# Splitting the projections between two tiles, moving the weights' rests to VectorE, and splitting the first keys and queries ahead of the attention

**Profiler page.** The page is one execution under the profiler, slowest core; times in us unless marked ns, Lnnn a source line. Parts: engine busy times, 40 slices in busy tenths (PEclk is TensorE's granted clock), DMA queues, the critical chain, the costliest instruction groups (busy, mean ns, idle before and its releaser), DMA issues. The chain is left out here.

```text
span 1613.4 us, 29152 instructions
## 1 busy us (share of the span) xinstructions
PE 1399.8 (87%) x10530; PEld 1028.2 (64%) x10530; DVE 944.8 (59%) x2189; ACT 578.4 (36%) x889; POOL 172.2 (11%) x136
## 2 busy tenths in 40 slices
PE   3898989998679999968998699999699999993587
PEld 1463636464456666647886588887588867772565
DVE  7857574757167777736758533333575934676332
ACT  2110101010267989835332222222343323443332
POOL 4000000000051000033403500000000030101000
PEclk9999999999879999988999799999799999996698
DMA  7869585969140000020041000000300312100101
GB/s 235 296 213 307 197 306 196 312 214 316 60 124 2 2 3 2 2 72 1 1 160 53 1 1 0 1 1 0 84 1 1 94 53 59 35 1 0 53 26 39
DMA packets 87333, 142.16 MB, mean 88 GB/s; under 512 B 21695, under 2 KB 23231, under 8 KB 87212
## 3 DMA queue, kind: packets, MB, share of 16 engines
q1 hardware_dynamic: 82186, 129.06, 24.4%
q10 hardware_dynamic: 5026, 11.46, 2.1%
HBM read 132.24 MB, written 8.24 MB: 87 GB/s over the span
## 5 line engine op out<-in xcount | busy, mean ns | idle before, releaser
L369 PE MATMUL banks<-raw,oh_d 128*64 128x512 f32 (+1 forms) x720 | 193.7, 612 | 19.4 <-DMA raw<-in_edge_attr_dram 19.4
L291 DVE TENSOR_SCALAR oh_s<-iota_s,src_f 128x1250 bf16<-128x1250 f16 x360 | 201.7, 560 | 0.2
L1019 DVE SCALAR_TENSOR_TENSOR er<-er,counts 125x500 f32<-125x500 f32 x200 | 143.2, 759 | 61.0 <-ACT er L1001 59.8
L289 DVE TENSOR_SCALAR oh_d<-iota_s,dst_f 128x64 f32<-128x64 f16 x360 | 95.5, 265 | 128.1 <-PE banks L369 98.5
L364 PEld LDWEIGHTS banks<-oh_s,oh_d 128*64 128x64 bf16 (+1 forms) x1080 | 67.2, 113 | 147.1 <-issue 119.6
L364 PE MATMUL banks<-oh_s,oh_d 128*64 128x418 bf16 (+1 forms) x1080 | 133.8, 353 | 29.7 <-DVE oh_s L291 26.3
L988 ACT ACTIVATE er<-banks,five 125x1000 f32<-125x1000 f32 x100 | 109.0, 1090 | 39.8 <-PE banks L931 38.2
L944 PE MATMUL banks<-er,vs 125*32 125x250 f32 x1600 | 107.4, 386 | 8.4 <-DVE er L1019 8.4
L1001 ACT ACTIVATE er<-er,five 125x1000 f32<-125x1000 f32 x100 | 112.1, 1122 | 0.0
L551 PE MATMUL banks<-moe_v2h,moe_ht 128*125 128x512 f32 x240 | 83.7, 425 | 0.0
L369 PEld LDWEIGHTS banks<-raw,oh_d 128*64 128x64 f32 (+1 forms) x720 | 54.3, 139 | 39.8 <-issue 24.6
(11 more groups left out here) (494 smaller groups left out, 3446.4 us busy)
## 6 DMA issues: line engine op xcount, KB each, us to landing
raw<-in_edge_attr_dram SPq DMA_DIRECT2D x360, 256.0 KB, 5.6
edge_counts<-cst ACTq DMA_DIRECT2D x5, 610.4 KB
counts<-edge_counts SPq DMA_DIRECT2D x5, 610.4 KB
gn_cin<-edge_counts SPq DMA_DIRECT2D x10, 305.2 KB
rows_x<-in_x_dram ACTq DMA_DIRECT2D x10, 250.0 KB
edge_sums<-es ACTq DMA_DIRECT2D x10, 250.0 KB
gn_ein<-edge_sums SPq DMA_DIRECT2D x10, 250.0 KB
out_dram<-rows_z SPq DMA_DIRECT2D x10, 250.0 KB
```

What stands on the lines that cost most here:

```text
L289: dve.tensor_scalar(oh_d[:, c, 0:hi - lo], iota_s[:, t * P + lo:t * P + hi], dst_f[:, ds(g, 1)], None, ALU.is_equal)
L291: dve.tensor_scalar(oh_s[:, c, 0:N], iota_s[:, 0:N], src_f[:, ds(g, 1)], None, ALU.is_equal).then_inc(s_oh[c], 8)
L369: ins = pe.matmul(banks[lo:hi, 4 * s + 3, :], oh_d[:, 2 * j + w, 0:hi - lo], raw[:, NS * half + 2 * j + w, :], start=start, stop=stop, ski ...
L1019: dve.scalar_tensor_tensor(a, a, HI, cnt, ALU.min, ALU.mult).then_inc(s_p, 1)
```

**Old kernel.**

- median of three runs: 1609.95 us (1604.77 to 1611.72)
- the profiled execution: 1615.22 us, span 1613.4 us
- busy in the span: PE 1399.8 us, DVE 944.8 us, ACT 578.4 us, POOL 172.2 us
- edge phase, from the start to TensorE's last transposes: 0 to 430.6 us
- attention, TensorE's first scores: at 446.6 us

**Task.**

```python
xn = _layernorm(x, axis=-1)
Q = (x @ Wq).reshape(N, H, d)   # x is xn here; K and V alike with Wk, Wv; H = 8, d = 64
score = jnp.einsum('ehd,ehd->eh', K[src], Q[dst]) * scale
score = jnp.exp(jnp.clip(score, -5.0, 5.0))[..., None]
msg = V[src] * score
wV = jax.ops.segment_sum(msg, dst, num_segments=N)
Z = jax.ops.segment_sum(score, dst, num_segments=N)
h_attn = (wV / (Z + 1e-06)).reshape(N, D)
...
agg = jax.ops.segment_sum(msg, tail, num_segments=num_nodes)   # second layer: rows of edge_attr_512 enter here
```

**Patch.** The ten products of a pair are split in two halves of five (keys and the first tile's values; queries and the second tile's values). The first half stays at the end of the odd tile, the second moves to the end of the even tile that follows; in the last tile both run. The rests of the projection weights are computed on VectorE, not on GpSimd. The last pair's counts are read by the attention from the tile they were made in, and the end of their store is waited for in the attention phase. The high parts and rests of the first heads' keys and the first pair's queries are made in the last edge tile; the other keys' rests move from GpSimd to VectorE.

```diff
-        cst = sb("cst", [P, NT, 2, P], U16)
-        wq, wk, wv = (sb.weights(nm, [128, KT, D]) for nm in ("wq", "wk", "wv"))
+        cst, kraw, qraw = early.cst, early.kraw, early.qraw
+        wk, (wq, wv) = early.wk, (sb.weights(nm, [128, KT, D]) for nm in ("wq", "wv"))
         xn = sb("xn", [P, 2, D], F32)
         xt = [sb(nm, [128, KT, 2, P], F32R) for nm in ("xh", "xl")]
-        w = Split(k, "akv", [piece for source, parts in zip(weights, (wk, wq, wv))
-                             for piece in halves(source.rearrange("(c p) f -> p c f", p=128), parts)])
+        split = Split(k, "akv", [piece for source, parts in zip(weights, (wk, wv, wq))
+                                 for piece in halves(source.rearrange("(c p) f -> p c f", p=128), parts)])
...
-        def place(m):
-            return banks[:, m % 4, 0:2 * P] if m < 2 * HP else banks[:P, m % 4, :]
+        def place(i, m):
+            b = 4 + (m - FIRST) % 3 if m >= FIRST and i + 1 < NP else m % 4
+            return banks[:P, b, :] if m % FIRST == HP else banks[:, b, 0:2 * P]
+        def kept(i, m):
+            half, f = divmod(m, FIRST)
+            cols = slice(2 * i * P, 2 * (i + 1) * P)
+            if f == HP:
+                return vs[:, 2 * i + half, :]
+            return qraw[:, i, 2 * f * P:2 * (f + 1) * P] if half else kraw[:, f, cols]
...
-            sp.wait_ge(s_stc, NP * 16)
+            sp.wait_ge(s_stc, (NP - 1) * 16)
...
-            for n in range(len(w.pieces)):
-                w.low(pool, n)
...
                     stats.first(dve, 0)
-                if t == 1:
-                    low(0, 0)
+                    split.low(dve, 0)
+                if t == 2:
+                    split.low(dve, 5)
                 if odd and i + 1 < NP:
                     x_stats(t + 2)
                     stats.first(dve, i + 1)
@@ -327,17 +336,24 @@
                     one_hots(t, u, at)
                 if t == 0:
                     rows(0)
-                elif odd:
+                    split.low(dve, 1)
+                if odd:
+                    if t == 1:
+                        split.low(dve, 3)
                     low(i, 1)
                     if i + 1 < NP:
                         rows(i + 1)
-                else:
-                    low(i, 0)
                 if t + 1 < NT:
                     now = chunks(dve, t + 1)
                 one_hots(t, dve.snap(u1 - UP), at)
-                if not odd and i + 1 < NP:
-                    x_stats(t + 2)
+                if t < 2:
+                    split.low(dve, 2 + 2 * t)
+                if not odd:
+                    if i + 1 < NP:
+                        x_stats(t + 2)
+                    low(i, 0)
+            early.keys_low(dve, 0)
+            early.queries_low(dve, 0)
...
-            def products(i):
-                pe.wait_ge(s_tre, 2 * i + 1)
+            def products(i, half):
+                last = i + 1 == NP
+                pe.wait_ge(s_tre, 2 * i + 1 + (half and not last))
                 pe.wait_ge(s_xl, 2 * i + 2)
-                for m in range(OUTS):
-                    if i == 0 and m % HP == 0:
-                        w.wait(pe, 2 * (m // HP) + 2)
-                    if m >= 4:
-                        pe.wait_ge(s_kqv, OUTS * i + m - 3)
-                    if m < 2 * HP:
-                        ins = product(pe, place(m), wk if m < HP else wq, xt, feature_tile(m % HP), range(KT))
+                if i == 0:
+                    split.wait(pe, 6 if half else 2)
+                for m in range(half * FIRST, (half + 1) * FIRST):
+                    if i == 0 and m == HP:
+                        split.wait(pe, 4)
+                    free = m - 3 if last or not half else m - 2
+                    if free > (0 if last else half * FIRST):
+                        pe.wait_ge(s_kqv, OUTS * i + free)
+                    if m % FIRST == HP:
+                        ins = product(pe, place(i, m), xt, wv, half_of(half), range(KT))
                     else:
-                        ins = product(pe, place(m), xt, wv, half_of(m - 2 * HP), range(KT))
+                        ins = product(pe, place(i, m), wq if half else wk, xt, feature_tile(m % FIRST), range(KT))
                     ins.then_inc(s_prod, 1)
             now = pairs_of_visits(pe, 0)
@@ -409,19 +429,26 @@
                     pe.wait_ge(s_es, t - 1)
                 if odd:
                     pe.wait_ge(s_xl, 2 * i + 1)
+                    if i:
+                        pe.wait_ge(s_kqv, OUTS * i)
                 elif t:
-                    pe.wait_ge(s_kqv, OUTS * i)
+                    pe.wait_ge(s_kqv, OUTS * (i - 1) + FIRST)
                 visit(r0, 0, t % 2, first=True)
                 if t:
                     counts_back(t - 1)
-                    rows_turned(i, odd)
+                if odd:
+                    rows_turned(i, 1)
                 with pe.Fori(r0, r1 - 16, step=16) as r:
                     visit(r, 1, t % 2)
                     visit(r + 16, 0, t % 2)
-                if t == 0:
-                    rows_turned(0, 0)
                 if odd:
-                    products(i)
+                    products(i, 0)
+                    if i + 1 == NP:
+                        products(i, 1)
+                else:
+                    if t:
+                        products(i - 1, 1)
+                    rows_turned(i, 0)
...
+            def keep(i, m):
+                act.wait_ge(s_prod, OUTS * i + m + 1)
+                act.copy(kept(i, m), place(i, m)).then_inc(s_kqv, 1)
             rows_in(0)
-            w.load(act)
+            split.load(act)
             rows_in(1)
-            for n in range(len(w.pieces)):
-                w.high(act, n)
+            for n in range(len(split.pieces)):
+                split.high(act, n)
             stats.root(act, 0)
             high(0, 0)
             for t in range(NT):
@@ -465,27 +496,24 @@
                          banks[:P, 4 * s:4 * s + 2, 0:4 * P].rearrange("p b (a f) -> p b a f", f=P))
                 act.copy(cst[:, 8:NT, s, :], banks[:P, 4 * s + 2, 0:2 * P].rearrange("p (a f) -> p a f",
                                                                                     f=P)).then_inc(s_tre, 1)
-                if s and t + 1 < NT:
-                    high(i + 1, 0)
-                elif not s:
-                    high(i, 1)
                 if s:
                     act.wait_ge(s_tre, t + 1)
                     act.dma_start(counts_d[i], cst[:, :, :, :]).then_inc(s_stc, 16)
+                    if i + 1 < NP:
+                        for m in range(FIRST, OUTS):
+                            keep(i, m)
+                        high(i + 1, 0)
                     continue
+                high(i, 1)
                 if i + 1 < NP:
                     stats.root(act, i + 1)
                 if i + 2 < NP:
                     rows_in(i + 2)
-                for m in range(OUTS):
-                    act.wait_ge(s_prod, OUTS * i + m + 1)
-                    if m < HP:
-                        out = kraw[:, m, 2 * i * P:2 * (i + 1) * P]
-                    elif m < 2 * HP:
-                        out = qraw[:, i, 2 * (m - HP) * P:2 * (m - HP + 1) * P]
-                    else:
-                        out = vs[:, 2 * i + m - 2 * HP, :]
-                    act.copy(out, place(m)).then_inc(s_kqv, 1)
+                for m in range(FIRST if i + 1 < NP else OUTS):
+                    keep(i, m)
+                    if m == FIRST and i + 1 == NP:
+                        early.keys_high(act.copy, 0)
+                        early.queries_high(act, 0)
...
+class AttentionEarly:
+    def __init__(self, k, sb, yq):
+        self.kl, self.kraw = sb.loaded("kl", [128, HP, N])
+        self.qraw = yq[:, :, :].rearrange("p (i t) f -> p i (t f)", t=2)
+        self.cst = sb("cst", [P, NT, 2, P], U16)
+        self.wk = sb.weights("wk", [128, KT, D])
+        at = sb.spans[-2][0]
+        self.kh = [k.nc.alloc_sbuf_tensor_at("kh0", [128, N], F32R, offset=at)]
+        self.qh = [k.nc.alloc_sbuf_tensor_at("qh0", [128, HP * 2 * P], F32R, offset=at + 5024)]
+        self.ql = [k.nc.alloc_sbuf_tensor_at("ql0", [128, HP * 2 * P], F32R, offset=at + 9056)]
+        self.s_stc = k.sem("s_stc")
+        self.s_kh = [k.sem(f"s_kh{p}") for p in range(HP)]
+        self.s_kl = [k.sem(f"s_kl{p}") for p in range(HP)]
+        self.s_qh, self.s_ql = k.sem("s_qh"), k.sem("s_ql")
+    def rest(self, sb):
+        self.kh += [sb(f"kh{p}", [128, N], F32R) for p in range(1, HP)]
+        self.qh += [sb("qh1", [128, HP * 2 * P], F32R)]
+        self.ql += [sb("ql1", [128, HP * 2 * P], F32R)]
+    def keys_high(self, copy, p):
+        copy(self.kh[p][:, :], self.kraw[:, p, :]).then_inc(self.s_kh[p], 1)
+    def keys_low(self, dve, p):
+        dve.wait_ge(self.s_kh[p], 1)
+        dve.tensor_tensor(self.kl[:, p, :], self.kraw[:, p, :], self.kh[p][:, :].bitcast(F32),
```

(72 more changed lines are left out.)

**Forecast.** TensorE was taken to bound the edge phase (about 1.39 us a step against VectorE's 1.23 us) and the attention. Gains of 24 + 10 + 12 = 46 us led from 1610 to 1564 us, with 1547 to 1583 us 8 times in 10.

**Effect.** New time over old: 0.9887, so faster.

| | median | ratio to the kernel before, 95% interval |
|---|---|---|
| before, in the same session | 1607.4 us (1601.8 to 1611.7) | |
| changed | 1589.3 us (1586.5 to 1590.7) | 0.9887 (0.985 to 0.9925) |

The change gains 18 us, where 46 us were forecast. The profiled execution of the changed kernel has a span of 1584.7 us.

The account below looks back on a forecast made before the run.

Parts of the forecast that it names:

- 24 us from waits in the edge phase: Edge phase: 14 us of TensorE's edge-row waits, 5 us of other VectorE waits, 5 us of slow matmuls behind waits.
- 10 us at its start: Edge phase start: weight rests moved to VectorE behind the first one-hots bring first steps about 11 us earlier; 10 us gained.
- 12 us between the phases: TensorE's 15.94 us gap before attention: without the store's wait and with splits done ahead, about 4 us is left.
- The DMA waits come from the long projections: Edge phase: ten projections (17 us) leave the twelve row buffers full, DMA falls to 0.03 busy, and rows can't catch up.
- the 14 us of row waits: Edge phase: projections in halves of 8.5 us let the ring go on filling, taking back 14 of 19.4 us.
- The other two terms of the 24 us: Edge phase: 5 us from the other VectorE waits and 5 us from matmuls that run slow behind a wait.
- late rows as a doubt: Edge phase start: first edge rows may land late; about 11 us earlier was entered as 10 us gained.
- is bound by TensorE and keeps its length: Attention behind the gap: TensorE sets its time, so its length stays and the 12 us gained ahead of it is kept.
- the two windows: Edge phase profile: DMA 0.93 busy, then 0.03 while TensorE does all ten projections in one odd tile.

**Why the prediction was wrong.**

The forecast was 1564 us, a gain of 46 us: 24 us from waits in the edge phase, 10 us at its start, 12 us between the phases. The change gained 18 us.

**Main cause.** TensorE's waits on edge rows in the edge phase come from five overloaded DMA engines, and the change doesn't touch that. Node rows, edge sums and counts move in transfers of 125 rows, which keep only 5 of the 16 engines busy (0.31 of all, 106 to 118 GB/s, where such transfers run alone, with exactly five packets under way for 10.6 of 12 us), while each buffer of edge rows needs its share from all sixteen. With these transfers cut in 112 and 13 rows, the same bytes and the same order (the even load, in what follows), the changed kernel took 1550.3 us in place of 1589.3 us and its waits on rows fell from 29.9 us to 2.0 us; the time in which only five to seven packets were under way, between 30 and 370 us, fell from 20.5 us to 6.0 us. Cut in 115 and 10 rows, as many transfers but nearly all of the load on the five engines still, it took 1593.1 us, with 27.5 us of waits and 21.8 us of such time.

**The step that failed.** "The DMA waits come from the long projections": the profile showed DMA at 0.93 busy, then at 0.03 during the ten projections, and the forecast took the ring of row buffers, full by then, for the cause of the late rows afterwards. With the projections in one piece the changed kernel waits 27.2 us on rows, and with the split 29.9 us; with the projections in one piece and an even load, 4.2 us. So of the 14 us of row waits that the split should have given back none came: their total rose by 10.5 us, from 19.4 us, 6.85 us of it in a wait for the first rows and the rest behind it. That they rose fits a TensorE that is ready sooner for rows that come no sooner, but no run separates this. The other two terms of the 24 us did come: the waits on VectorE behind the start fell by 9.6 us, where 5 us were forecast, and TensorE's products ran faster by 5.6 us, as forecast (5 us), with the granted clock at 1.2 GHz for 6.8 us in place of 17 us. Undoing the split alone delayed the edge phase's end by 11.9 us and cost 8 us of time (ratios to the kernel before of 0.9939 and 0.9887): a gain, but a third to a half of the 24 us.

**The start.** 10 us were forecast from fast one-hots; the prediction named late rows as a doubt and priced them at no more than 1 us. VectorE was ready early, though by less than the 11 us of the forecast: the first products began 7.5 us earlier. Then TensorE waited 6.85 us for the first edge rows, which landed at 26.2 us; by the third step 4 us were left. With the even load the rows landed at 20.9 us, and the third step began 8.3 us earlier than in the kernel before with the same cut. The late rows were the five engines again: four of the 125-row transfers, of node rows, are issued ahead of the first edge rows.

**Between the phases.** The gap of TensorE shrank by 13.0 us, from 15.94 us to 2.96 us, and the forecast was 12 us. But the step that the attention behind it "is bound by TensorE and keeps its length" missed: the first weighing now waits 8.3 us for the counts to come back from DRAM, in 125-row transfers over five engines, and 5.5 us of the gain were lost. The last store of counts, which is no longer waited for before the attention, is part of that: it was issued 0.8 us before the load, and in the 12 us from 420 us the store moved 0.63 MB and the load 0.64 MB with five packets under way. In the kernel before, the load began when the store had landed, and hid behind the splitting of keys and queries. With the even load the weighing waits for ScalarE's exponentials again.

**The sum.** Measured at the first weighing: 12.5 us in the edge phase, start included (forecast 34 us), plus 13.0 us between the phases, less 5.5 us for the counts: 19.9 us by the two traces up to there, 18 us by the medians. On an even load the kernel before takes 1578.9 us and the changed one 1550.3 us, so even then the whole change is worth 28.5 us and not 46 us. There the split moves the edge phase's end by 9.0 us, 5.3 us of it in one-hot waits and 2.2 us in row waits: as a cure for row waits it was over-sized in any case.

**What to carry to other kernels.**

Look at DMA's busy share where one kind of transfer runs alone: here 0.31, at a third of the rate of other stretches (106 against 316 GB/s), meant that five engines carried it, and every transfer spread over all engines then waited for those five. Give transfers a row count that divides by sixteen, or cut off the remainder, before engines' programs are rearranged around a "DMA wait". And before a wait is put down to what happened ahead of it, ask what would be left of it if that were gone: here the two windows told when DMA stood still, not why the rows came late afterwards.

**What the hardware showed unexpectedly.**

DMA can look saturated and be slow: with TensorE waiting for rows its busy share was 0.93 at 262 GB/s from 149 to 156 us. An edge-row packet of 2048 bytes took 113 ns there in the median, against 84 ns from 77 to 124 us; the cause of that is open. In stretches of 47 us from 77 to 359 us the changed kernel moved 245 to 272 GB/s, and with an even load 260 to 303 GB/s. Cutting the transfers of 125 rows into 112 and 13 was worth 39 us of 1589 us, with nothing else changed in the program but the semaphore counts.

VectorE's one-hots of 1250 columns took 2.67 us beside GpSimd's subtractions and 0.54 us without. The Trainium skill, "SBUF — State Buffer", section "SBUF: two separate sides", says that GpSimd shares a port pair with VectorE, which uses it in a two-port mode or for a second input from SBUF, and that the pair is locked for a whole instruction by whichever starts first while the other blocks. The trace agrees in that the one-hots, at 2.67 us, last about as long as one of GpSimd's subtractions beside them (4.66 us for two) and are back at 0.54 us when GpSimd ends; ports and modes it doesn't show.
